# Attention in float32r: heads packed two to the array's rows, single-bank exponentials, double-bank maxima, and value products in two halves

### What does this kernel compute?

```python
B, S = x.shape                      # 2, 2048; D_MODEL 256, 16 heads of 16
h = emb[x]
Q, K, V = (heads(wq, bq), heads(wk, bk), heads(wv, bv))
score = jnp.einsum('bhsd,bhtd->bhst', Q, K) / jnp.sqrt(jnp.float32(D_K))
attn = jax.nn.softmax(score, axis=-1)
o = jnp.einsum('bhst,bhtd->bhsd', attn, V)
return o.transpose(0, 2, 1, 3).reshape(B, S, D_MODEL) @ wo + bo
```

### Which lines change?

Q and K are kept as two float32r parts and three products of parts are stacked, 48 rows per head, 50 with the maximum's two rows. Two heads share the array: one in rows 0 to 63, the other in rows 64 to 127. A maximum block and a turned score of the other half of the rows are issued one behind the other. The maximum blocks have four banks and VectorE reduces two banks per instruction; the turned scores have three banks and ScalarE takes the exponential of one bank per instruction. The probabilities have four buffers instead of two, and the value products come two steps late instead of one, in two halves of 256 columns, one half after every second pair. The maxima run five steps and one chunk ahead instead of two chunks; their transposed rows are split by ScalarE and GpSimd and stored by four transfers instead of three. In the projection the bf16 splits of q and k are replaced by one ScalarE and one VectorE pass.

```diff
-PARTS = 3
-
-Q_PART = [0, 0, 1, 1, 0, 2, 1]
-K_PART = [0, 1, 0, 1, 2, 0, 2]
+HP = HG // 2
+PARTS = 2
+
+Q_PART = [0, 0, 1]
+K_PART = [0, 1, 0]
 KQ = DK * len(Q_PART)
 KQM = KQ + PARTS
...
-                        nc.vector.tensor_copy(part[0], full[a][:, :, :]).then_inc(step, 1)
...
-                        nc.vector.tensor_tensor(rest[:, :, :], full[a][:, :, :], part[0], ALU.subtract).then_inc(step, 1)
...
-                        nc.vector.tensor_copy(part[1], rest[:, :, :]).then_inc(step, 1)
...
-                        nc.vector.tensor_tensor(part[2], rest[:, :, :], part[1], ALU.subtract).then_inc(parts_ok[a], 1)
...
+                        for m in range(KD):
+                            dve.wait_ge(high_ok[a], ONE + KD * n + m + 1)
+                            last = nc.vector.scalar_tensor_tensor(
+                                out=parts[a][:, buf, 1, m], in0=ps_qk[a][:, m], scalar=b_col[a][:, m:m + 1],
+                                in1=parts[a][:, buf, 0, m].bitcast(FP32), op0=ALU.add, op1=ALU.subtract)
+                        last.then_inc(parts_ok[a], 1)
...
-        k_st = sb("a_k", [P, 2, HG, S], BF16)
-        q_st = sb("a_q", [P, 2, NC, HG, CH], BF16)
+        SR, MR, PR, LAG = 3, 4, 4, 2
+        k_st = sb("a_k", [P, 2, HP, S], F32R)
+        q_st = sb("a_q", [P, 2, NC, HP, CH], F32R)
         v_st = sb("a_v", [P, 2, NT, HG, VW], FP32)
...
+        ps_s = pb("a_ps_s", [P, SR, CH], FP32)
+        ps_m = pb("a_ps_m", [P, MR, CH], FP32)
         ps_o = pb("a_ps_o", [P, CH], FP32)
         ident32 = sb("a_ident32", [P, P], FP32)
...
+        EARLY = 5
+
+
+
+        ITEMS = HG * NT
+        HEADS = [1, 0, 3, 2]
+        NEG = 54
+        OPS = 2 * (BLK // MR)
...
+        def turned(i):
+
+            return ps_s[:, slot(i) % SR]
+
+        def maxed(r, b):
+
+            return 2 * r + b // 2 + 1
+
+        ps_n = ps_s[0:NM, NEG % SR, 0:P]
...
+                        first, pair = h % 2 * (P // 2), h // 2
...
+                                rows = src[part[i], bass.ds(g, 1), h].rearrange("g d s -> (g d) s")
+                                dst = stack[first + i * DK:first + (i + 1) * DK, buf].bitcast(FP32)
...
                                 else:
...
+                                    sp.dma_start(dst[:, :, pair], rows.rearrange("d (c s) -> d c s", s=CH)
                                                  ).then_inc(loaded[buf][h], 16)
...
+                    for r in range(2):
+                        for i in range(PARTS):
+                            row = r * (P // 2) + KQ + i
+                            dst = q_st[row:row + 1, buf, bass.ds(c, 1)].bitcast(FP32).rearrange("a c h (s n) -> a (c h s) n", n=P)
+                            sp.dma_start(dst, neg_rows[r * NM // 2:(r + 1) * NM // 2, i].bitcast(FP32)).then_inc(neg_in, 16)
...
-                    pool.nop(nofuse=True)
-                    nc.gpsimd.tensor_copy(neg_parts[:, 1], neg_rest[:, :]).then_inc(neg_step, 1)
-                    pool.wait_ge(neg_step, ONE + m * 3 + 3)
...
+                    pair, st, tc, half = i // 32, i // 8 % 4, i // 2 % 4, i % 2
+                    row = half * (P // 2)
+                    nc.tensor.matmul(ps_m[:, i % MR], q_st[row:row + KQ, buf, c, pair, st * P:(st + 1) * P],
+                                     k_st[row:row + KQ, buf, pair, tc * CH:(tc + 1) * CH],
+                                     start=True, stop=True).then_inc(m_scored, 1)
...
+                def transpose_neg(m):
+                    pe.wait_ge(neg_ok, ONE + m + 1)
+                    nc.tensor.transpose(ps_n, neg[:, :], ident32[:, :]).then_inc(neg_ps, 1)
...
+                    if q >= 0:
...
+                            pe.wait_ge(neg_h, ONE + e + 2)
...
+                            pe.wait_ge(exped, ONE + e * ITEMS + (q if q <= NEG else q - 1) + (q != NEG))
...
+                def turned_score(buf, c, t, h):
+
+                    row = h % 2 * (P // 2)
+                    nc.tensor.matmul(turned(HG * t + HEADS.index(h)), k_st[row:row + KQM, buf, h // 2, t * P:(t + 1) * P],
+                                     q_st[row:row + KQM, buf, c, h // 2], start=True, stop=True).then_inc(scored, 1)
...
+                def values(buf, t, half):
+
+                    cols = slice(half * CH // 2, (half + 1) * CH // 2)
                     for h in range(HG):
-                        last = nc.tensor.matmul(ps_o[h * VW:(h + 1) * VW, :], v_st[:, buf, t, h],
-                                                probs[:, t % 2, h], start=t == 0, stop=t == NT - 1)
-                    last.then_inc(pv_done, 1)
-
...
+                        last = nc.tensor.matmul(ps_o[h * VW:(h + 1) * VW, cols], v_st[:, buf, t, h],
+                                                probs[:, t % PR, h, cols], start=t == 0 and half == 0, stop=t == NT - 1 and half == 1)
+                    if half:
+                        last.then_inc(pv_done, 1)
...
+                    pe.wait_ge(neg_in, ONE + 32 * PARTS * (e + 1))
...
+                        block, ahead = (first, 1) if t + EARLY < NT else (second, 2)
+                        for j in range(HG):
+                            i = HG * t + j
+                            m = (i + HG * EARLY) % BLK
+                            if i == NEG and with_neg:
+                                pe.wait_ge(exped, ONE + e * ITEMS + NEG - SR + 1)
+                                transpose_neg(e + 1)
+                            if block is not None:
+                                m_buf, m_c = block
+                                if m_buf != buf and m_c == 0 and m % 32 < 2:
+                                    pe.wait_ge(loaded[m_buf][2 * (m // 32) + m % 2], ONE + loads)
+                                max_free(e + ahead, m)
+                            turned_free(e, i, with_neg)
+                            turned_score(buf, c, t, HEADS[j])
+                            if block is not None:
+                                max_score(m_buf, m_c, m)
+                            if j % 2 and (t >= LAG or v_buf is not None):
+                                if j == 1:
+                                    pe.wait_ge(exped, ONE + e * ITEMS + HG * (t - LAG + 1))
+                                if j == 1 and t == LAG:
+                                    pe.wait_ge(o_copied, ONE + e)
+                                values(v_buf if t < LAG else buf, (t - LAG) % NT, j // 2)
...
+                for i in range(w_count):
+                    w_transpose(pe, i)
+                    if i == W_NEG:
+                        transpose_neg(0)
+                    item = W_AFTER + i
+                    max_blocks(item // BLK, 0, item // BLK, item % BLK, item % BLK + 1, loads if item < BLK else None)
...
+                    nc.scalar.activation(neg_col[:, :], ps_n, ACT.Copy)
+                    nc.scalar.activation(neg_rows[:, 0], ps_n, ACT.Copy).then_inc(neg_h, 1)
...
+                        if t >= PR or not first:
...
+                        for j in range(HG):
+                            i = HG * t + j
+                            if i == NEG and with_neg:
...
                                 copy_neg(e + 1)
...
+                            act.wait_ge(scored, ONE + e * ITEMS + i + 1)
+                            nc.scalar.activation(probs[:, t % PR, HEADS[j]], turned(i), ACT.Exp, scale=float(DK) ** -0.5).then_inc(exped, 1)
+                            if t == LAG - 1 and j == HG - 1 and not first:
+                                copy_out(e)
...
-                    for i in range(BLK):
-                        dve.wait_ge(m_scored, ONE + m * BLK + i + 1)
...
-                        nc.vector.reduce_max(mx[:, i // NC, i % NC:i % NC + 1], bank(i), AX.X).then_inc(m_maxed, 1)
...
+                    for r in range(BLK // MR):
+                        for b, wide in ((0, 2), (2, 2)):
+                            i = MR * r + b
+                            dve.wait_ge(m_scored, ONE + m * BLK + i + wide)
+                            if i == 0:
+                                dve.wait_ge(neg_ok, ONE + m)
+                            nc.vector.reduce_max(mx[:, i:i + wide], ps_m[:, b:b + wide], AX.X).then_inc(m_maxed, 1)
...
+                    dve.wait_ge(m_maxed, ONE + (m + 1) * OPS)
+                    dve.wait_ge(neg_ps, ONE + m)
+                    nc.vector.reduce_max(neg.rearrange("p (r a) -> p a r", r=2), mx.rearrange("p (a t r) -> p a r t", t=NC, r=2),
+                                         AX.X, negate=True).then_inc(neg_ok, 1)
```

More of the change, by code:

```diff
@@ L6 @@
 FP32 = mybir.dt.float32
-BF16 = mybir.dt.bfloat16
+F32R = mybir.dt.float32r
 I32 = mybir.dt.int32
@@ L37 @@
 FF, RK = 1024, 64
-TWO_BF16_ONES = float(np.array([0x3F803F80], np.uint32).view(np.float32)[0])
 ONE = 1
@@ L93, in embed_and_project @@
         hT = sb("p_hT", [P, 2, KD, CH], FP32)
-        full = [sb(f"p_full{n}", [P, KD, CH], FP32) for n in "qk"]
-        rest = sb("p_rest", [P, KD, CH], FP32)
-        parts = [sb(f"p_parts{n}", [P, 2, PARTS, KD, CH], BF16) for n in "qk"]
```

(119 more changed lines are left out.)

115 lines of the change are left out of this document (39 added, 76 removed).

### Where does the old version spend its time?

How to read it: one execution, slowest core, us unless ns; L and a number is a source line. 1 busy time by engine, 2 the same in 40 slices (tenths; PEclk the granted TensorE clock), 3 DMA queues, 4 the chain that set the end, 5 groups by cost and what they waited for, 6 DMA issues and landing times. The chain is left out here.

```text
span 3844.0 us, 63170 instructions
## 1 busy us (share of the span) xinstructions
PE 3472.5 (90%) x19905; PEld 1871.5 (49%) x19905; DVE 3029.0 (79%) x4056; ACT 2675.4 (70%) x3762; POOL 1549.8 (40%) x1349
## 2 busy tenths in 40 slices
PE   7699999999999999964899999999999999988698
PEld 4223333323322333213476677677677777666454
DVE  5799999989988999714499988988899988999122
ACT  2246666666666666751589889889888899987133
POOL 3000000000000000000388888888888888889000
PEclk9779999999999999986899999999999999999799
DMA  5510101010101010015011111111111111111412
GB/s 138 139 61 4 42 4 42 4 43 4 42 4 43 4 43 4 4 54 162 28 51 56 56 51 61 56 51 65 58 56 61 56 56 62 51 51 50 149 71 77
DMA packets 122195, 202.98 MB, mean 53 GB/s; under 512 B 25728, under 2 KB 68768, under 8 KB 121952
## 3 DMA queue, kind: packets, MB, share of 16 engines
q1 hardware_dynamic: 101328, 174.16, 14.0%
q10 hardware_dynamic: 19088, 21.37, 1.8%
q0 software_dynamic: 1536, 4.20, 0.7%
HBM read 148.42 MB, written 50.86 MB: 52 GB/s over the span
## 5 line engine op out<-in xcount | busy, mean ns | idle before, releaser
L661 DVE TENSOR_REDUCE a_mx<-a_ps_m 128x1 f32<-128x512 f32 x2048 | 1311.4, 685 | 158.7 <-PE a_ps_m L520 141.1
L1075 POOL TENSOR_TENSOR m_g<-m_hs,m_cb 128x512 f32<-128x512 f32 x1024 | 1295.1, 1288 | 214.7 <-DVE m_hs L1373 203.1
L632 ACT ACTIVATE a_probs<-a_ps_s 128x1024 f32<-128x1024 f32 x1024 | 995.0, 1020 | 467.0 <-PE a_ps_s L557 466.2
L1373 DVE TENSOR_TENSOR_SCAN m_hs<-m_da,m_carry,m_ps_x 128x512 f32<-128x512 f32 x768 | 956.8, 1269 | 105.0 <-PE m_ps_x L1148 63.3
L520 PE MATMUL a_ps_m<-a_k,a_q 112*128 112x512 bf16 x2048 | 732.6, 394 | 42.5 <-DMA a_q<-q_scr 26.9
L1148 PE MATMUL m_ps_x<-m_ident,m_bu 128*128 128x128 f32 x4096 | 639.7, 280 | 103.7 <-DVE m_hs L1373 92.8
L1291 ACT ACTIVATE m_da<-m_delta,m_a_cur 128x512 f32<-128x512 f32 x1024 | 720.1, 713 | 3.6 <-DVE m_hs L1373 3.5
L1148 PEld LDWEIGHTS m_ps_x<-m_ident,m_bu 128*128 128x128 f32 x4096 | 486.5, 143 | 443.1 <-issue 315.8
L1276 ACT ACTIVATE m_bu<-m_dut,m_bt 128x512 f32<-128x512 f32 x896 | 638.9, 713 | 26.9 <-PE m_ps_x L1148 26.7
L1160 PE MATMUL m_ps_y<-m_ident,m_g 128*128 128x128 f32 x4096 | 630.1, 277 | 6.6 <-POOL m_g L1075 5.1
L557 PE MATMUL a_ps_s<-a_q,a_k 115*128 115x512 bf16 (+1 forms) x2048 | 611.8, 381 | 1.4
(11 more groups left out here) (155 smaller groups left out, 2346.6 us busy)
## 6 DMA issues: line engine op xcount, KB each, us to landing
m_cb<-c_scr SPq DMA_DIRECT2D x128, 512.0 KB, 3.6
y_scr<-m_ysb SPq DMA_DIRECT2D x16, 1024.0 KB, 6.7
ffn_y<-y_scr SPq DMA_DIRECT2D x16, 1024.0 KB, 10.1
a_k<-k_scr SPq DMA_DIRECT2D x224, 64.0 KB, 2.2
a_q<-q_scr SPq DMA_DIRECT2D x224, 64.0 KB, 2.6
m_xn<-xn_scr SPq DMA_DIRECT2D x16, 512.0 KB, 4.9
q_scr<-p_partsq SPq DMA_DIRECT2D x24, 256.0 KB, 2.4
k_scr<-p_partsk SPq DMA_DIRECT2D x24, 256.0 KB
```

Of the source, the lines that this page charges most:

```text
L632: nc.scalar.activation(probs[:, t % 2, 2 * half:2 * half + 2], ps_s[half][:, :, :], ACT.Exp, scale=float(DK) ** -0.5).then_inc(exped, 1)
L661: nc.vector.reduce_max(mx[:, i // NC, i % NC:i % NC + 1], bank(i), AX.X).then_inc(m_maxed, 1)
L1075: nc.gpsimd.tensor_tensor(g[:, t % NG], hs[:, t % NHS], cb[:, quarter % 2, n % CQ], ALU.mult).then_inc(g_ok, 1)
L1373: nc.vector.tensor_tensor_scan(hs[:, t % NHS, rev], da[:, t % NDA, rev], ps_x[:, t % NX, rev], carry[:, n, i:i + 1] if p else 0.0, ALU.mul ...
```

### How long did it take before?

| what | value |
|---|---|
| measured time, median of 3 | 3846.9 us |
| profiled execution, its own time | 3845.9 us |
| its span in the trace | 3844.0 us |
| TensorE busy | 3472.5 us (90%) |
| VectorE busy | 3029.0 us (79%) |
| ScalarE busy | 2675.4 us (70%) |
| GpSimd busy | 1549.8 us (40%) |
| granted TensorE clock, mean | 0.956 |

### Faster or slower?

New time over old: 0.970, so faster.

The changed kernel takes 3733.2 us (median of 4 runs, 3720.59 to 3741.96) against 3846.7 us: a ratio of 0.970, with a 95% interval of 0.9672 to 0.9729. The span of the profiled execution falls from 3844.0 to 3731.3 us.

What follows compares the result with a forecast made beforehand. TensorE was to stop being the bound, with ScalarE (2.4 us) and VectorE (2.44) close together and 2.6 taken a step. Steps -123, start -37, projection -10 and late maxima +16 made about -155: 3690 us, range 3590 to 3850.

Steps and rivals of the forecast that it cites:

- The main cause: In attention, a maximum product and a score product run side by side; eight products cost four slots, 4 x 0.22 = 0.88 us.
- TensorE would need only about 2.0 us a step: In attention, 0.88 us for eight products, 1.06 for value products and some overhead; TensorE stops being the bound.
- exponentials of one bank: In attention, ScalarE's four single-bank exponentials a step were put at 0.60 us each, 2.4 together.
- double reductions: In attention, VectorE's two double reductions a step replace four single ones at 0.685 us; estimated 1.22 each, 2.44 together.
- The 2.6 us taken for a step: In attention, ScalarE's 2.4 and VectorE's 2.44 sit close together, fed by one in-order queue through small rings; 2.6 us taken.
- 123 had been forecast: Gain over attention's steps: 512 steps x 0.24 = -123 us.
- The start's 37 us: Start of attention: 84 maximum blocks ahead instead of 128, 1.22 a pair instead of 0.685 each; 51 instead of 88 us, -37.
- The projection's 10 us: The projection loses three of four VectorE passes over q and k; -10 us allowed.
- The late row maxima: In attention, row maxima are ready only 2.5 steps before use; up to 0.5 us for each of 32 chunks, +16.
- The two halves of the value products: In attention's steps, halving the value products was counted only as some overhead on their 1.06 us, within TensorE's about 2.0.

### Why was the prediction right, and which of its steps were not?

The forecast was 3690 us, faster, with 3590 to 3850 as the range; measured were 3733.2. The gain was 114 us where some 155 had been expected.

- **The main cause was forecast: score products of two heads side by side in the two halves of the array's rows.** It holds. In the trace a turned score and a maximum block start together, and a pair occupies TensorE for 0.34 us. With every product widened to all rows, so that none can run beside another, the same kernel took 4126 us, a step 3.40 us instead of 2.48, at a granted clock of 1.00 in both. So without the overlap the change would have been 7.3% slower than the kernel before. That kernel's step was 2.84: 1.84 for eight score products and 1.00 for one value group. The widened one's is 2.26 for the eight and 1.14 for two value groups of 256 columns; its products too start 0.23 apart, but 0.34 and 0.32 beside a value group. The Trainium skill, "TensorE: Matmul & The Clock Gate", Part 3, says that products in different row groups run concurrently. This trace agrees (starts at 901.80 for both). That part of the Trainium skill puts the cost of a second product beside the first at about 4 ns. Here it was far more: 0.34 us for a pair where one product streams in about 0.23. It is also the Trainium skill's statement there that a weight load overlaps a running product only when the row group differs. The run with all rows in each product doesn't bear this out: its weight loads of 0.19 us share their rows with the running product, and the products still start 0.23 apart.

- **That TensorE would need only about 2.0 us a step and stop being the bound was wrong.** The mis-sized terms: a pair was put at 0.22 and takes 0.34 (four of them 1.34 instead of 0.88), and the value products were put at 1.06 and take 0.57 twice, 1.14. The sum is 2.48, exactly the measured step. With each reduction's input halved (1.22 to 0.69 us) the kernel stayed at 3728 us and the step at 2.48; with half of the value products left out as well, a chunk fell from 40.4 to 36.6 us wherever the clock was up. So TensorE sets the step.

- **ScalarE and VectorE had more room than forecast.** The durations were right: exponentials of one bank were put at 0.60 and took 0.596, double reductions at 1.22 and took 1.224. But a step was charged with whole durations, 2.4 and 2.44, and instructions that follow each other without a gap overlap in part. With the value products in one piece, four double reductions in a row took 4.62 us, 1.13 apart, so two need about 2.26. With part of the value products left out, 38 exponentials in a row took 20.74 us, 0.54 apart, so four need no more than about 2.2.

- **The 2.6 us taken for a step came out by luck, not for the reason given.** The mean from the first exponential to the last output copy is 1333.6 / 512 = 2.605, and this stretch gave 122 us where 123 had been forecast. Behind that mean stand a steady 2.55 (40.76 a chunk) set by TensorE, two pauses that cost 30.1 us against 16.3 before, and a short tail that gained less.

- **The start's 37 us did not come.** The forecast was 51 us for 84 maximum blocks computed ahead, 1.22 a pair, in place of 88 for 128. From the first block to the first turned score it took 80.6 us, and 79.1 before; the first exponential is 4.5 us later, 233.3 against 228.7. The step that failed is the price of a block: 64 of the 84 alternate with one 128-row transposition of a weight each, which the forecast left out. Block and transposition take 1.13 us, so two blocks take 2.25, and TensorE is busy for all of 170 to 200 us. With all rows in each product, block and transposition take 0.64 at the same granted clock of 0.50. The difference, 0.49 for each of 64, is 31 us: it comes from alternating half-array blocks with full-array products. The clock is at 0.50 here from about 127 to 246 us. With all rows in each product the lower level cost little, 1.28 us for two blocks against 1.14 at 1.00; what 48-row blocks in this alternation would take at 1.00, no run shows. Two more terms count: the 128 blocks before had cost 9 us less than the forecast took, and ScalarE now issues eight weight stores from 228.0 to 233.2 us, between the first turned score and the first exponential, which delays the latter by some 4 us; before, it issued them from 186.8 to 194.5.

- **The projection's 10 us did not come either.** Its last VectorE work ended 2.5 us earlier. VectorE wasn't what the stage waited for: before the change it already idled 2.9 to 3.2 us ahead of each batch of q and k, waiting for ScalarE.

- **The late row maxima, for which 16 us had been allowed, cost next to nothing.** At a chunk's start the first turned score comes 0.60 us after the value group, where 0.57 is usual (862.95 to 863.55). A chunk does take 1.1 us more than 16 steps of 2.48. Of this, 0.20 is the transposition of the maxima and 0.34 a value group that waits for the output copy; the rest is small gaps at the chunk's start and at VectorE's final reduction.

- **The two halves of the value products** were treated as a small overhead. They are a part of the gain: with the value products in one piece the kernel took 3798.5 us, 65 more. A steady chunk took 42.53 us instead of 40.76, because ScalarE ran dry for 0.55 us in each step and TensorE then waited for its banks. That is 53 us over thirty chunks. The other 12 are a balance: a last chunk at the lower level of the clock, 56.9 us instead of 34.4, a few slower chunks near the start and the end, and pauses that cost 21 us less.

### What carries over to other kernels?

Products with at most 64 contraction rows are worth packing two to the array only if neighbours in the queue alternate halves: here the same work cost 3.40 us a step with all products spanning the array and 2.48 with pairs side by side. Keep such products from alternating singly with full-array ones: in the start of this kernel that cost 0.49 us each time. When an engine is relieved, sum its new step from start-to-start distances before calling it free; 0.12 us per pair decided here who the bound was. And where a small ring of banks feeds a second engine, cut a long block of the first in two: this alone took a chunk from 42.53 to 40.76 us.

### What was not expected of the hardware?

- With float32r products of 48 to 50 rows one after the other in the same half, TensorE stayed at 1.2 GHz from 127 to 3293 us although it was busy for 40.00 of 40 us; the kernel took 5463 us. With 112 to 114 rows in the same kind of products the clock was 1.00. The Trainium skill, "TensorE: Matmul & The Clock Gate", Part 1, says that sustained activity releases the throttle. A busy TensorE in the profile was not enough for that in this run.
- At a granted clock of 0.50, a 48-row product of 512 columns and a 128-row transposition took 1.13 us in turn, and a 112-row product and the same transposition 0.64.
- After pauses in TensorE's queue the clock was low for 6.8 us both times in the kernel before (5.8 us of pause each) and for 30.7 and 20.5 us in the changed one (3.4 and 1.7 us of pause, then 2.9 and 2.6). One such chunk took 57.6 instead of 40.8 us. This length varies: in the run with idle products at the start, whose loop is the same, it was 6.8 and 17.1 us. With fewer value products the low stretches grew (up to 229 us), and the four runs spread over 180 us: taking work off TensorE made the kernel less steady.
- float32r streams about one column per cycle: 512-column products started 0.43 us apart at 1.2 GHz and 0.23 at 2.4 GHz, close to bf16's 0.22 before.
